# Cross-attention over three near keys: a strided sum becomes two additions, the norms change engine, first and last tiles are reordered

**Trace summary.** How to read it: one execution, slowest core, us unless ns; L and a number is a source line. 1 busy time by engine, 2 the same in 40 slices (tenths; PEclk the granted TensorE clock), 3 DMA queues, 4 the chain that set the end, 5 groups by cost and what they waited for, 6 DMA issues and landing times.

```text
span 582.4 us, 7263 instructions
## 1 busy us (share of the span) xinstructions
PE 517.2 (89%) x2236; PEld 400.8 (69%) x2236; DVE 528.6 (91%) x583; ACT 266.6 (46%) x624; POOL 340.3 (58%) x344
## 2 busy tenths in 40 slices
PE   7937899989998999899998999899998999888674
PEld 6725687677776777677776777678776877655453
DVE  6309999999999999999999999999999999999990
ACT  6722544364445444364445444354544444344322
POOL 1403457556765667566765667566765666666433
PEclk9975899999999999999999999989998999999978
DMA  7697878978998999979998899979988898987601
GB/s 262 224 396 258 285 284 296 347 289 302 363 310 303 326 335 328 336 285 309 360 312 304 324 335 327 340 284 320 364 302 277 309 323 315 321 306 277 240 20 75
DMA packets 46826, 172.99 MB, mean 297 GB/s; under 512 B 5632, under 2 KB 5632, under 8 KB 38592
## 3 DMA queue, kind: packets, MB, share of 16 engines
q0 software_dynamic: 9216, 100.67, 51.3%
q1 hardware_dynamic: 37568, 71.82, 32.8%
HBM read 147.17 MB, written 25.30 MB: 296 GB/s over the span
## 4 chain that ended last, share of the span: by engine, by line
DVE 51%; issue 35%; DMA 5%; POOL 2%; ACT 2%; SPq 2%; PE 2%; DVEq 0%; POOLq 0%
DVE o L465 19%; DVE near L422 18%; DVE ps L447 3%; DVE ps L451 2%; DVE near L458 2%; DVE den L436 2%; DMA c_in<-ct 2%; DMA near<-table,token_idx 2%; DVE den L442 2%; PE ps L206 1%; DVE rms_t L481 1%; DMA c_rows<-cN 1%; SPq L168 1%; POOL stage L719 1%; DMA stage<-woT 1%
## 5 line engine op out<-in xcount | busy, mean ns | idle before, releaser
L701 POOL DMA_INDIRECT near<-table,token_idx x64 | 62.8, 981 | 147.5 <-DVE o L465 146.1
L206 PE MATMUL ps<-w_hi,x_hi 128*128 128x512 f32 x256 | 108.3, 423 | 33.4 <-DVE near L422 29.9
L465 DVE TENSOR_REDUCE o<-near 128x512 f32<-128x1536 f32 x64 | 122.7, 1918 | 0.0
L458 DVE TENSOR_TENSOR near<-near,ps 128x1536 f32<-128x1536 f32 x64 | 112.2, 1753 | 2.2
L430 DVE TENSOR_REDUCE score<-near 128x48 f32<-128x1536 f32 x64 | 112.2, 1753 | 2.2
L422 DVE TENSOR_TENSOR near<-near,ps 128x1536 f32<-128x1536 f32 x64 | 111.8, 1747 | 0.0
L206 PE MATMUL ps<-w_hi,o_hi 128*128 128x512 f32 x264 | 111.7, 423 | 0.0
L206 PE MATMUL ps<-w_lo,o_hi 128*128 128x512 f32 x264 | 105.7, 400 | 0.0
L206 PE MATMUL ps<-w_hi,o_lo 128*128 128x512 f32 x264 | 105.2, 398 | 0.0
L206 PE MATMUL ps<-w_hi,x_lo 128*128 128x512 f32 x256 | 104.6, 409 | 0.0
L206 PE MATMUL ps<-w_lo,x_hi 128*128 128x512 f32 x256 | 104.6, 408 | 0.0
(11 more groups left out here) (67 smaller groups left out, 668.3 us busy)
## 6 DMA issues: line engine op xcount, KB each, us to landing
x_in<-xt SPq DMA_DIRECT2D x64, 256.0 KB, 6.7
stage<-xN SPq DMA_DIRECT2D x64, 256.0 KB, 6.4
out<-stage SPq DMA_DIRECT2D x64, 256.0 KB, 5.8
table<-kv SPq DMA_DIRECT2D x16, 512.0 KB
c_in<-ct SPq DMA_DIRECT2D x16, 256.0 KB, 5.6
c_rows<-cN SPq DMA_DIRECT2D x16, 256.0 KB, 6.8
stage<-wkT SPq DMA_DIRECT2D x4, 256.0 KB, 5.1
stage<-wvT SPq DMA_DIRECT2D x4, 256.0 KB, 6.1
```

The source lines that it names most:

```text
L206: last = nc.tensor.matmul(out, rows[part_r][:, c], w_part[part_w][:, w, c], start=c == 0 and n == 0, stop=c == C - 1 and n == len(TERMS) - 1)
L458: nc.vector.tensor_tensor(v, v, by_row(weights(n)).unsqueeze(3).broadcast_to([P, NEAR, NH, HD]), ALU.mult)\
L465: nc.vector.tensor_reduce(o[:, n % 2], values_near(n).rearrange("p j f -> p f j"), axis=AX.X, op=ALU.add)\
L701: nc.gpsimd.indirect_dma_start(near[:, n % NG], None, tables[b], bass.IndirectOffsetOnAxis(ap=token_idx[:, n:n + 1].bitcast(U32), axis=0))\
```

**Starting point.**

| what | before |
|---|---|
| time, median of 3 runs | 583.52 us (583.27 to 583.68) |
| the profiled execution's own time | 584.2 us |
| its span in the profile | 582.4 us |
| busy: PE, DVE, ACT, POOL | 517.2, 528.6, 266.6, 340.3 us (89%, 91%, 46%, 58%) |
| granted TensorE clock, mean | 0.961 of full speed |
| mean busy share of the DMA engines, 100 to 300 us | 0.92 |
| chain that ended last | DVE 51%, issue 35%, DMA 5% |
| one 128x512 addition on POOL (`x_rows` plus `y`), mean | 1298 ns |
| DVE busy in 560 to 570 us, and behind 570 us | 8.20 us, 0.00 us |

**Task.**

```python
B, T, D = x_tokens.shape                       # 16, 512, 512
q = split(rmsnorm(x_tokens, gamma_q) @ Wq.T)
kn = rmsnorm(ctx, gamma_kv)
k = split(kn @ Wk.T)
v = split(kn @ Wv.T)
mask = (jnp.abs(ctx_pos - ctx_index_per_token[:, :, None]) <= 1)[:, None]
scores = jnp.einsum('bhqd,bhkd->bhqk', q, k) / math.sqrt(hd)
w = jnp.square(jax.nn.relu(scores))
w = jnp.where(mask, w, 0.0)
denom = jnp.maximum(w.sum(-1, keepdims=True), EPS_DEN)
out = jnp.einsum('bhqk,bhkd->bhqd', w / denom, v)
return x_tokens + out @ Wo.T
```

**Patch.**

- The product of values and weights is made in two instructions: row 0 goes into a bank of PSUM, rows 1 and 2 stay in `near`. POOL adds row 2 to row 1, and DVE adds that sum to the bank; together they take the place of one strided reduction over three rows. The bank is taken from the transposes, which had two and keep one.
- The sums of the weights stand in PSUM, in place of the SBUF tile `den`.
- Of the norm's small operations POOL does all but the square root (ACT) and the reciprocal (DVE).
- The output weights (`WO`) are loaded after the first fetch has landed, and their low parts are made by POOL in steps 1 and 2. The context of the third sequence is loaded ahead of them, the table's main rows are written ahead of its edge rows, and the orders of ACT's, POOL's and PE's first instructions are changed to go with it.
- For the last tile ACT takes the high part straight from PSUM and DVE the low part; for the last two tiles DVE adds the residual, straight from PSUM.

```diff
 # sums of weights
-            nc.vector.tensor_reduce(den[:, n % 2], square[:, n % 2].rearrange("p (j h) -> p h j", j=NEAR),
+            nc.vector.tensor_reduce(total(n), square[:, n % 2].rearrange("p (j h) -> p h j", j=NEAR),
                                     axis=AX.X, op=ALU.add).then_inc(den_ready, 1)
...
 # multiply_values
-            nc.vector.tensor_tensor(v, v, by_row(weights(n)).unsqueeze(3).broadcast_to([P, NEAR, NH, HD]), ALU.mult)\
-                .then_inc(share_ready, 1)
+            w = by_row(weights(n)).unsqueeze(3)
+            nc.vector.tensor_tensor(ps[:, SUM_BANK].rearrange("p (h i) -> p h i", i=HD), v[:, 0],
+                                    w[:, 0].broadcast_to([P, NH, HD]), ALU.mult).then_inc(share_ready, 1)
+            nc.vector.tensor_tensor(v[:, 1:NEAR], v[:, 1:NEAR], w[:, 1:NEAR].broadcast_to([P, NEAR - 1, NH, HD]),
+                                    ALU.mult).then_inc(share_ready, 1)
 
         def sum_values(dve, n):
-            dve.wait_ge(share_ready, n + 1)
+            dve.wait_ge(pair_ready, n + 1)
+            dve.wait_ge(share_ready, 2 * n + 2)
             if n >= 2:
                 dve.wait_ge(turn_done, n - 1)
-            nc.vector.tensor_reduce(o[:, n % 2], values_near(n).rearrange("p j f -> p f j"), axis=AX.X, op=ALU.add)\
-                .then_inc(o_ready, 1)
+            nc.vector.tensor_tensor(o[:, n % 2], ps[:, SUM_BANK], values_near(n)[:, 1], ALU.add).then_inc(o_ready, 1)
...
+        def add_shares(pool, n):
+            pool.wait_ge(share_ready, 2 * n + 2)
+            v = values_near(n)
+            nc.gpsimd.tensor_tensor(v[:, 1], v[:, 1], v[:, 2], ALU.add).then_inc(pair_ready, 1)
...
 # pool_step
+            if 2 <= n < NT + 2:
+                add_shares(pool, n - 2)
             if n + 3 < NT:
                 x_low(pool, n + 3)
-            if 3 <= n < NT + 3:
+            if 3 <= n < NT + 2:
                 output_low(pool, n - 3)
             if n + 2 < NT:
                 fetch(pool, n + 2)
...
-            if n >= 4:
+            if 4 <= n < NT + 2:
                 add_residual(pool, n - 4)
+            if t == 1 and b % 2 and b + 4 < B:
+                rms_mean(pool, b // 2 + 2)
+            if t == 3 and b % 2 and b + 4 < B:
+                rms_scale(pool, b // 2 + 2)
+            if n == 0:
+                rms_scale(pool, 1)
+            if 1 <= n <= 2:
+                for c in range(2 * n - 2, 2 * n):
+                    output_weight_low(pool, c)
...
 # narrow_sync
             write_table(sp, 0)
-            for c in range(C):
-                load_weight(sp, 3, c)
+            load_ctx(sp, 2)
+            for b in range(2, 4):
+                load_c_rows(sp, b)
             load_x_rows(sp, 0)
             load_x_rows(sp, 1)
             write_table(sp, 1)
             load_x(sp, 3)
-            for b in range(2, 4):
-                load_c_rows(sp, b)
-                load_ctx(sp, b)
+            load_ctx(sp, 3)
+            sp.wait_ge(near_loaded[0], 16)
+            for c in range(C):
+                load_weight(sp, 3, c)
+            load_c_rows(sp, 4)
...
 # narrow_dve, ahead of its steps
-            rms_mean(dve, 1)
-            rms_scale(dve, 1)
-            for c in range(C):
-                weight_low(dve, 3, c)
             for n in range(NT + 2):
                 dve_step(dve, n)
+            last_output_low(dve)
+            for n in range(NT - 2, NT):
+                last_residual(dve, n)
```

More of the change, by code:

```diff
@@ L150, in xattn_program @@
             "product_ready score_ready den_ready den_bound inv_ready weight_ready share_ready o_ready")
-        rms_step, last_step, c128_lo_ready, ident_ready, nought_ready = one("rms_step last_step c128_lo_ready ident_ready nought_ready")
+        inverse_ready, o_lo_last, last_out_ready = one("inverse_ready o_lo_last last_out_ready")
+        last_step, c128_lo_ready, ident_ready, nought_ready = one("last_step c128_lo_ready ident_ready nought_ready")
         x_hi_ready, x_sum_ready, turned_ready, o_hi_ready, y_ready = one(
@@ L158, in xattn_program @@
         positive_ready, weight_raw = one("positive_ready weight_raw")
+        mean_ready, rms_step, wo_low_ready, pair_ready = one("mean_ready rms_step wo_low_ready pair_ready")
         x_lo_ready, o_lo_ready, out_ready, guard_ready, c_lo_ready, steps_ready = one(
@@ L208, in project_rows @@
             return last
-        Q_BANK, TURN_BANK, Y_BANK, KV_BANK, SMALL_BANK = 0, 2, 4, 6, 7
+        Q_BANK, TURN_BANK, SUM_BANK, Y_BANK, KV_BANK, SMALL_BANK = 0, 2, 3, 4, 6, 7
         FIRST_BANK = {("k", 0): KV_BANK, ("v", 0): Y_BANK + 1, ("k", 1): TURN_BANK, ("v", 1): Q_BANK + 1}
-        EDGE_BANK = (Y_BANK, TURN_BANK + 1)
+        EDGE_BANK = (Y_BANK, SUM_BANK)
         AHEAD = 2
@@ L229, in inverse, with total, pair_columns @@
             return ps[:, SMALL_BANK, NH * (n % 2):NH * (n % 2) + NH]
+        def total(n):
+            return ps[:, SMALL_BANK, 2 * NH + NH * (n % 2):2 * NH + NH * (n % 2) + NH]
         def weights(n):
-            at = 2 * NH + NEAR * NH * (n % 2)
+            at = 4 * NH + NEAR * NH * (n % 2)
             return ps[:, SMALL_BANK, at:at + NEAR * NH]
+        def pair_columns(pair):
+            return slice(2 * (pair % 2), 2 * (pair % 2) + 2)
         def load_x(sp, n):
@@ L244, in load_x_rows @@
                 sp.wait_ge(stored[n % NN], 16 * (n // NN))
+            elif n >= C:
+                sp.wait_ge(wo_low_ready, n - C + 1)
             else:
@@ L270, in write_table @@
                 .then_inc(table_written[b], 16)
+            if b == 0:
+                sp.wait_ge(nought_ready, 1)
+            sp.dma_start(tables[b][0:1], edge[32:33].rearrange("p a d -> p (a d)")).then_inc(table_written[b], 16)
+            if b == 0:
+                sp.wait_ge(edge_ready, 2)
+            sp.dma_start(tables[b][P + 1:P + 2], edge[b:b + 1].rearrange("p a d -> p (a d)"))\
+                .then_inc(table_written[b], 16)
         def store_output(sp, n):
-            sp.wait_ge(out_ready, n + 1)
+            if n < NT - 2:
+                sp.wait_ge(out_ready, n + 1)
+            else:
+                sp.wait_ge(last_out_ready, n - NT + 3)
             sp.dma_start(out_dram[n // T, :, n % T], x_rows[:, n % NN]).then_inc(stored[n % NN], 16)
@@ L313, in narrow_sync @@
                     write_table(sp, b + 1)
-                if t == 0 and b + 4 < B:
-                    load_c_rows(sp, b + 4)
+                if t == 2 and b + 5 < B:
+                    load_c_rows(sp, b + 5)
                 if t == 2 and b + 4 < B:
@@ L355, in pe_turn @@
             pe.wait_ge(o_ready, n + 1)
[L356 to L359, removed]
+            if n:
+                pe.wait_ge(turned_ready, n)
             else:
@@ L364, in pe_turn @@
                 cols = slice(c * P, (c + 1) * P)
-                last = nc.tensor.transpose(ps[:, TURN_BANK + n % 2, cols], o[:, n % 2, cols], ident[:])
+                last = nc.tensor.transpose(ps[:, TURN_BANK, cols], o[:, n % 2, cols], ident[:])
             last.then_inc(turn_done, 1)
         def pe_result(pe, n):
-            pe.wait_ge(o_lo_ready, n + 1)
+            if n == NT - 1:
+                pe.wait_ge(o_lo_last, 1)
+            else:
+                pe.wait_ge(o_lo_ready, n + 1)
             if n >= 2:
@@ L375, in pe_result @@
                 pe.wait_ge(edge_ready, 1)
-                pe.wait_ge(wlo_ready, 16)
+                pe.wait_ge(wo_low_ready, C)
             project_rows(ps[:, Y_BANK + n % 2], WO, o_hi[:, n % 2], o_lo[:, n % 2]).then_inc(y_done, 1)
@@ L393, in pe_step @@
                     pe_values(pe, b + AHEAD, KV_BANK, half)
+            if n == NT + 1:
+                pe_result(pe, n - 4)
             if 3 <= n < NT + 3:
                 pe_turn(pe, n - 3)
-            if n >= 4:
+            if n >= 4 and n != NT + 1:
                 pe_result(pe, n - 4)
@@ L408, in narrow_pe @@
                 pe_values(pe, 0, FIRST_BANK["v", 0], range(c, c + 1))
-            pe_edge(pe, 1)
+            for k in range(2):
+                pe_edge(pe, k)
             pe_keys(pe, 1, FIRST_BANK["k", 1])
@@ L441, in bound_sums @@
             dve.wait_ge(guard_ready, n + 1)
-            nc.vector.tensor_scalar(den[:, n % 2], den[:, n % 2], guard[:, n:n + 1], None, ALU.max)\
+            nc.vector.tensor_scalar(total(n), total(n), guard[:, n:n + 1], None, ALU.max)\
                 .then_inc(den_bound, 1)
@@ L446, in invert_sums @@
             dve.wait_ge(den_bound, n + 1)
-            nc.vector.reciprocal(inverse(n), den[:, n % 2]).then_inc(inv_ready, 1)
+            nc.vector.reciprocal(inverse(n), total(n)).then_inc(inv_ready, 1)
         def scale_weights(dve, n):
@@ L456, in multiply_values @@
             dve.wait_ge(weight_ready, n + 1)
+            if n:
+                dve.wait_ge(o_ready, n)
             v = values_near(n).rearrange("p j (h i) -> p j h i", i=HD)
-            nc.vector.tensor_tensor(v, v, by_row(weights(n)).unsqueeze(3).broadcast_to([P, NEAR, NH, HD]), ALU.mult)\
```

(122 more changed lines are left out.)

8 lines of the change are left out of this document (removed).

**Effect.** Faster: a run takes 10.4% less time than it did.

The changed kernel takes 522.88 us (522.06 to 523.35), against 583.60 us (583.27 to 583.98) for the kernel before in the same comparison: a ratio of 0.8958, 95% interval 0.8942 to 0.8973.

A forecast was written before the change was run, and what follows sets the result against it. The prediction took DVE to bound the kernel before, and PE and the transfers together after, at 7.75 us a tile. Gains of 16 us (loop), 5 (last tiles), 10 (start) and 4 (end) sum to 35 us: 548 us, between 533 and 562.

The forecast's parts named there:

- VectorE bounds the kernel before: In the tile loop before the change: DVE, busy for 196.32 of 200 us, holds the pace at 8.0 us a tile.
- VectorE then needs some 6.7 us a tile: DVE in the loop: addition about 0.6 us for the 1918 ns reduction, split product perhaps 0.1 us more; 1.2 us less.
- The pace falls from 8.0 to 7.75 us a tile, about 0.3 us, 16 us in all: Tile loop: PE and the transfers together hold 7.75 us a tile, gaining 0.3 us over 54 tiles, 16 us.
- the starts of the groups: PE in the loop: these raise the 7.4 us of 30 matmuls a tile to about 7.6 us.
- can't be packed perfectly: Transfers in the loop: 7.4 us a tile of busy time, not to be packed without gaps, so 7.75 us is expected.
- A little less again by the norm's operations: DVE in the loop: the norm's operations leaving it bring a little beyond the 1.2 us, to some 6.7 us a tile.
- Transfers and TensorE bound it together: Tile loop after the change: PE at about 7.6 us and transfers at 7.4 us a tile together bound it at 7.75 us.
- 0.92 of the stretch, 7.4 us a tile: Transfers in the loop: their busy share, taken as 7.4 us a tile, stands close behind DVE as a limit.
- The start: First tiles: DVE is busy for 1.28 us of 20, behind transfers and norms that the new order moves away; 10 us gained.
- the last tiles: The last eight tiles, without keys and values: about 0.7 us gained each, 5 us.
- the end: Last chain: two POOL operations and copies fall away, 4 us gained.
- The strongest way to a slower time: Loop: POOL delays DVE and fetches by over 1.2 us a tile over 64 tiles; about 590 us; slower 0.05, same 0.02.

**Why the gain was larger than predicted.**

The main cause of the 61 us: the strided sum of 1.92 us lay on VectorE, which was busy for 196 of 200 us and set the pace of 8.14 us a tile; its successor there takes 0.68 us, and TensorE, now without any gap, sets the pace at 7.4 us. "Pace" is the mean time from one tile's score reduction on VectorE to the next one's, from the fourth tile to the 57th. The pace alone gives 41.6 us over these 53 tiles; the granted clock was 1.00 from 100 to 300 us before and after, so it is not the clock. The kernel before with only the two additions took 537.65 us, 46 us less than before; with the strided sum put back into the changed kernel it took 562.84 us, 21 us less.

- **"VectorE bounds the kernel before": right.** The sum put back brought VectorE to 196.30 of 200 us and the pace to 7.90 us.
- **"VectorE then needs some 6.7 us a tile": right.** Tiles without a wait take 6.71 us. The addition takes 0.68 us (0.6 forecast), the split product 0.16 us more than the whole one (0.1 forecast).
- **"The pace falls from 8.0 to 7.75 us a tile, about 0.3 us, 16 us in all": the step that failed.** It fell by 0.79 us a tile, 41.6 us over 53 tiles. Two terms were off.
  - The new pace was put at 7.75 us, and 7.35 us were measured: 0.40 us, or 21 us over 53 tiles. The 7.4 us reckoned from the distance of two matmuls and the transposes was the whole of TensorE's need: 917 matmuls in 200 us are 7.42 us a tile, and the transposes of one tile and of the next start 7.43 or 7.44 us apart (over the 53 tiles it is 7.35 us, as the first and the last have fewer matmuls). The prediction raised it to 7.6 us for "the starts of the groups", but in the full engine only one start in a tile is late, by 0.09 us, the one behind the transposes. The trace of the kernel before showed that already: the transposes of its second to fifth tile start at 74.14, 81.57, 89.01 and 96.44 us, 7.43 to 7.44 us apart. Then the prediction went on to 7.75 us, with transfers that "can't be packed perfectly" beside TensorE. The transfers held nothing back: with half of x and of the output left out of them, 15% of the bytes, the pace stayed at 7.35 us.
  - The old pace was put at 8.0 us (8.04), by dividing 450 us by the 56 reductions that start in them, though they hold only 55.3 tiles from start to start. From the fourth tile to the 57th it was 8.14 us: tiles of 7.87 us, and two of each eight that carried the norm and took 2.3 us more together. That is the other 0.10 us, 5 us.
- **"A little less again by the norm's operations": too small as a term, and not additive.** With the sum left strided and the rest of the change in place, the tiles that had carried a norm fell to the length of the others, which is worth 12.3 us over the 53 tiles. With the additions it is worth little: the additions alone already fill TensorE (198.74 of 200 us), at 7.43 us a tile. The additions alone (46 us) and the rest alone (21 us) come to 67 us, together they give 61.
- **"Transfers and TensorE bound it together": TensorE, narrowly.** With 8 matmuls for a tile's queries in place of 12 TensorE had idle time and the pace fell only to 7.27 us, the time to 516.56 us. With the transfers lightened as well it came to 7.16 us and 513.43 us. What stands next is the loop in which POOL starts a fetch late in its list, the fetch takes 8.4 us to land, VectorE waits for it, and POOL waits for VectorE. POOL is close to full in it, with 16.2 us of waits in 350. How much of the 7.16 us belongs to each link was not taken apart.
- **The busy share of the transfers was read as a need.** "0.92 of the stretch, 7.4 us a tile" would have left nothing of the new 7.35 us; the bytes of a tile, the same as before, went through at 355 GB/s in place of 323. The Trainium skill says of the 16 DMA engines, in "Perfetto Trace Analysis", Identifying the Most-Contended Engine, that occupancy is misleading for them. The runs agree: shares of 0.99 and 0.88 went with the same pace.
- **The start (10 us forecast, 8.7 measured), the last tiles (5 and 7.2), the end (4 and 3.3): near enough.** The first tile starts 14.5 us earlier, but its successors wait for their fetches and 5.8 us are lost up to the fourth. The last tiles gain 1.0 us each where 0.7 was forecast. With the strided sum put back 6.6 us of the start's gain were left, so most of it belongs to the rest of the change; what each reordering gave, and the end, were not tried by themselves.
- **The strongest way to a slower time, POOL in VectorE's loop delaying both by 1.2 us a tile, did not come about.** VectorE waited for POOL's addition for 2.7 us in all, in two places at the end. The bank of PSUM had a part in that, but the outcome did not hang on it: with row 0 kept in SBUF VectorE's addition took 1166 ns, POOL's subtraction behind it 1531 in place of 1299 ns, and the kernel 538.61 us (one run), 15.7 us more and still 45 us less than before.

**What to carry to other kernels.**

When the engine that sets the pace is relieved, take as the next limit the start-to-start distances of the runner-up's instructions, added up over a tile (7.43 us here); put nothing on top of it unless a gap is seen in a stretch where that engine was already full, and look for such a stretch in the trace of before: here three tiles near its start had it. Take the old pace between two like points of the loop, not as a stretch divided by a count. A wait that names a transfer may only be its late start: ask which engine held the instruction that started it, and halve the bytes to be sure. If POOL is to take work from VectorE, let VectorE's part read one of its operands from PSUM.

**What the hardware showed beside it.**

In these traces an operation of VectorE with two operands in SBUF waits for POOL's instruction to end, at both sizes seen, 128x2 and 128x512. In the kernel before the norm's 128x2 operation took 1.22 us where the same one took 0.16 us at the start, and it ended as POOL's subtraction did (310.51 + 1.29 us). DVE's rows, then POOL's:

```profile
310.60 1.22 DVE L481 SCALAR_TENSOR_TENSOR rms_t<-rms_t,rms_a 128x2 f32<-128x2 f32 x1
311.85 0.16 DVE L484 SCALAR_TENSOR_TENSOR rstd<-rms_t,rms_r 128x2 f32<-128x2 f32 x1
...
310.51 1.29 POOL L684 TENSOR_TENSOR x_lo<-x_in,x_hi 128x512 fp32r<-128x512 f32 x1
```

The addition of 512 columns does the same: 681 ns with one operand in PSUM, 1166 ns in the mean with both in SBUF. The Trainium skill has this in "SBUF — State Buffer", Who interferes with whom: a VectorE instruction with two SBUF inputs contends with a GpSimd instruction that reads SBUF. The trace agrees with 1166 beside 681 ns. The bound of the weights' sums, an operation of 128x16 with its tensor in SBUF, took 0.23 us in most tiles and 1.31 to 1.32 us in eight of 64 when POOL had the addition as well, 428 ns in the mean; with that tensor in PSUM all 64 took 0.23 or 0.24 us. That it was POOL that it waited for was not tried by itself.
